# Writing out VectorE's program of the dense stage over all groups

### What does this kernel compute?

```python
edge_index = jnp.stack([src, dst])
h = jnp.maximum(_layernorm(x, axis=-1), 0.0)
x = x + _L0_gnn_ref(h, edge_index, ...)   # two attention convolutions, 4 heads
h = jnp.maximum(_layernorm(x, axis=-1), 0.0)
x = x + _L1_gnn_ref(h, edge_index, ...)   # two SAGE convolutions, 128 -> 256 -> 128
h = jnp.maximum(_layernorm(x, axis=-1), 0.0)
x = x + _L2_gnn_ref(h, edge_index, ...)   # two GCN convolutions and an embedding of 16 rates
h = jnp.maximum(_layernorm(x, axis=-1), 0.0)
x = x + _L3_gnn_ref(h, edge_index, edge_type_16, ...)   # 16 relations out of 8 bases
return x
```

### What does the change do?

VectorE's walk over the periods no longer uses the hardware loop: a Python loop emits all 53 periods with constant turn numbers. The steps, their order, their waits and their signals stay the same, and the other engines keep `walk`.

```diff
                 else:
                     step(100 * late + q, i, u, P)
+
+    def walk_written_out(step):
+
+        for n in range(NG + SPAN - 1):
+            period(n // CHAINS + 1, n % CHAINS, step)
 
     def walk(eng, step):
 
...
                     add(last, u, xr[u][:wd, :, :], wd).then_inc(out_ready[u].sem, 1)
 
-            walk(dve, step)
+            walk_written_out(step)
 
         @block.gpsimd
```

### What did one profiled run look like?

How to read it: one execution, slowest core, us unless ns; L and a number is a source line. 1 busy time by engine, 2 the same in 40 slices (tenths; PEclk the granted TensorE clock), 3 DMA queues, 4 the chain that set the end, 5 groups by cost and what they waited for, 6 DMA issues and landing times. The chain is left out here.

```text
span 4401.0 us, 72013 instructions
## 1 busy us (share of the span) xinstructions
PE 3631.9 (83%) x19261; PEld 2537.6 (58%) x19261; DVE 3137.8 (71%) x8009; ACT 2396.0 (54%) x5541; POOL 2905.4 (66%) x2636
## 2 busy tenths in 40 slices
PE   2999999999995888688897998775656667779997
PEld 2777778888873555455554555553334456445554
DVE  4888888999974999699993332555654445679997
ACT  2787778888863888466662222443333334334443
POOL 2777777777764888466656541776767777565565
PEclk9999999999997999899998999677877667899998
DMA  2676665555542333355555663665536444444443
GB/s 56 175 189 186 180 177 195 192 195 192 196 169 80 116 110 113 116 183 180 179 162 191 190 188 111 206 197 155 151 107 197 141 140 149 155 77 81 85 81 45
DMA packets 362408, 658.79 MB, mean 150 GB/s; under 512 B 75406, under 2 KB 139587, under 8 KB 362236
## 3 DMA queue, kind: packets, MB, share of 16 engines
q1 hardware_dynamic: 220876, 453.63, 32.0%
q0 software_dynamic: 91968, 113.47, 13.4%
q10 hardware_dynamic: 49392, 89.94, 5.5%
HBM read 300.04 MB, written 359.48 MB: 150 GB/s over the span
## 5 line engine op out<-in xcount | busy, mean ns | idle before, releaser
L1388 POOL DMA_INDIRECT sage_rows<-table,kept_src_rows x392 | 383.7, 979 | 283.6 <-issue 111.1
L1388 POOL DMA_INDIRECT gcn_rows<-table,kept_src_rows x392 | 391.4, 999 | 139.0 <-issue 119.2
L2059 POOL DMA_INDIRECT out_x<-relational_total,relational_add_row x196 | 316.2, 1613 | 214.2 <-DMA out_x<-relational_total,relational_add_row 137.0
L707 PE MATMUL dense_bank<-dense_w_lr,dense_g_f 128*128 128x128 f32 (+1 forms) x3136 | 369.1, 276 | 12.8 <-ACT dense_g_f L778 7.7
L707 PEld LDWEIGHTS dense_bank<-dense_w_lr,dense_g_f 128*128 128x128 f32 (+1 forms) x3136 | 359.9, 192 | 15.5 <-ACT dense_g_f L778 8.7
L2135 ACT ACTIVATE relational_weighed<-relational_low,relational_coef 128x128 f32<-128x128 f32 x784 | 218.9, 376 | 198.1 <-PE relational_low L2100 198.1
L319 ACT ACTIVATE dense_h<-dense_xr,dense_norm_shift,dense_norm_scale 128x128 f32<-128x128 f32 (+1 forms) x784 | 311.2, 481 | 1.1 <-DVE dense_norm_shift L296 1.1
L1417 DVE TENSOR_TENSOR_SCAN sage_sums<-run_mask,sage_sums,sage_bank 128x512 f32<-128x512 f32 (+1 forms) x98 | 125.4, 1280 | 227.2 <-PE sage_bank L336 223.7
L904 POOL DMA_INDIRECT row_of_node<-kept_slot_rows,kept_put_rows x196 | 195.1, 995 | 107.9 <-DVE dense_rate_b L837 58.1
L336 PE MATMUL gcn_bank<-gcn_ident,gcn_rows 128*128 128x128 f32 x392 | 80.6, 342 | 219.4 <-DVE gcn_rows L1405 219.3
L273 DVE BATCH_NORM_STATS2 dense_norm_stats<-dense_xr 128x6 f32<-128x128 f32 x1176 | 241.0, 278 | 28.7 <-issue 27.0
(11 more groups left out here) (294 smaller groups left out, 10417.1 us busy)
## 6 DMA issues: line engine op xcount, KB each, us to landing
table<-dense_h SPq DMA_DIRECT2D x144, 512.0 KB
table<-dense_tab SPq DMA_DIRECT2D x144, 512.0 KB
attend_x_row<-slots_x_rows SPq DMA_DIRECT2D x98, 256.0 KB, 2.9
table<-attend_row SPq DMA_DIRECT2D x98, 256.0 KB
sage_x_f<-slots_x_f SPq DMA_DIRECT2D x98, 256.0 KB, 3.5
table<-sage_row ACTq DMA_DIRECT2D x98, 256.0 KB
slots_x_f<-sage_next_x ACTq DMA_DIRECT2D x98, 256.0 KB
gcn_own<-table SPq DMA_DIRECT2D x98, 256.0 KB, 2.8
```

Of the source, the lines that this page charges most:

```text
L707: ins = pe.matmul(bank[u][:wd, j, :], g[:, j, :wd], w_lr[:, c, side * D:(side + 1) * D], start=(c == 0), stop=(c == 1))
L1388: pl.indirect_dma_start(self.rows[u][:, t, :], None, self.table, bass.IndirectOffsetOnAxis(ap=self.idx[:, self.ph.down(i, u), t:t + 1], ax ...
L2059: pl.indirect_dma_start(out, bass.IndirectOffsetOnAxis(ap=add_row[u][:, t:t + 1], axis=0), total[u][:, t, :], None, compute_op=ALU.add).th ...
```

### How long did it take before?

| what | value |
|---|---|
| timed median | 4420.08 us |
| span of the profiled execution | 4401.0 us |
| TensorE busy, whole span | 3631.9 us (83%) |
| VectorE busy, whole span | 3137.8 us (71%) |
| ScalarE busy, whole span | 2396.0 us (54%) |
| GpSimd busy, whole span | 2905.4 us (66%) |
| from 800 to 1000 us, inside the dense stage | TensorE 199.56, VectorE 182.34, ScalarE 164.75, GpSimd 153.34 us busy |

### Faster or slower?

New time over old: 0.9954, so close to no change.

Written out, the kernel takes 4387.59 us (median of 20 runs, 4377.31 to 4394.4) against 4405.31 us of the kernel before (20 runs, 4393.63 to 4427.31): a ratio of 0.9954 with a 95% interval from 0.9944 to 0.9965, which is 17.7 us less, or 15 to 25 us by the interval. The profiled execution after has a span of 4377.3 us, the one before of 4401.0 us.

What follows compares the result with a forecast made beforehand. The prediction took TensorE to bound the dense stage wherever VectorE's loop ends do not hold it up. Three slow turns gave 9.1 + 7.3 + 6.9 = 23.3 us, nearly all kept: 4420.1 - 22 = 4398 us, range 4376 to 4424 us.

Steps and rivals of the forecast that it cites:

- the jump back waits for its code: VectorE's loop ends in the dense stage: unexplained idle stretches, up to 6.7 us each, are the jump back refetching loop code.
- The term of 23.3 us: First half of dense stage: three turns of 106.0, 104.2 and 103.8 us against 96.9 us undisturbed, 9.1 + 7.3 + 6.9 us.
- Behind data traffic: First half of dense stage: loop code is fetched again behind scatters and stores that load the DMA engines (share 0.68 against 0.52).
- No gain in the second half: Second half of dense stage: stretches under about 1 us, TensorE has work queued, so removing them is worth nothing.
- Straight code that comes late: VectorE's written-out code: late fetches of 2.6 us in each of 25 loaded periods would give 4462 us; slower by over 0.5%: 0.07.
- ScalarE's and TensorE's own loops would show in VectorE's place: Their kept loops' own refetch may be hidden by VectorE's wait, losing part of the gain; called likelier than late straight code.
- Nearly all reaches the end: Stages after the dense stage only start earlier, so nearly all of 23.3 us reaches the end, as 22 us.

### Why was the prediction right, and where it was off?

- **The main cause.** VectorE's hardware loop ran dry at the end of each turn, and in the first half of the stage, while GpSimd scatters slot numbers (the loaded half; the second is the quiet one), long enough to stop TensorE, which bounds the stage. In the profiled execution before, the five periods behind those loop ends were 1.4, 4.3, 7.5, 6.3 and 4.3 us too long; written out, all are 24.64 to 24.81 us, and the stage fell from 1190.2 to 1166.2 us. With the loop kept for turns 8 to 12 alone the stage took the same 1166.1 us. With the loop kept for turns 2 to 7 alone the kernel had no gain in time (ratio 1.001, interval 0.9992 to 1.0029), though the stage took only 1172.6 us in its one profiled execution; that stays unexplained.
- **That the jump back waits for its code: borne out in part.** At each of the ten loop ends of the profiled execution one packet of instructions comes in shortly ahead of VectorE's next step, which follows 1.0 to 1.4 us behind the packet's end in the quiet half and 1.5 to 4.0 us behind it in the loaded one. The queue of these packets has 131 in the program with the loop and 105 without. The Trainium skill, "Runtime: NRT & Kernel Launch", section "Instruction fetch mechanics", says that code is fetched ahead only in sequence and that a taken branch to code outside the current window stalls for a DMA fetch. The trace agrees in where VectorE stands: for 0.45 to 1.21 us at quiet loop ends, 2.27 to 6.69 us at loaded ones, and nowhere over 0.3 us between 200 and 1400 us of the straight program, where a packet that took 2.3 us held up nothing. What makes a loaded stretch long is only partly seen: at one of the five ends the packet itself took 2.8 us, at the other four 0.3 to 0.5 us, and most of those stretches lay behind its end.
- **The term of 23.3 us, from three turns of 104 to 106 us against 96.9 us: the right size, in part by luck.** The stage fell by 24.0 us against the profiled execution before and by 23.1 us against the mean of three. Two errors of about 5 us cancelled in it: against the 98.6 us that four periods under the scatters now take, the three turns were only 7.4 + 5.6 + 5.2 = 18.2 us too long. The rest, 1.4 + 4.3 = 5.7 us, lay behind the loop ends before and after them, which the prediction had put at a microsecond or so.
- **"Behind data traffic", by scatters and stores: too wide.** With the scatters of slot numbers left out, no loop end took more than 1.9 us, the turns lasted 97.1 to 97.6 us, and the loads and stores went on at 195 GB/s. Then writing out was worth 1.5 us (1158.8 against 1157.3 us). So the scatters are needed for the long stretches, and loads and stores alone do not make them; scatters without stores were not tried.
- **No gain in the second half: right.** There the same four periods take 96.90 us with the loop and 97.10 us without; gaps of about a microsecond are swallowed by the work that TensorE has queued. Under load, too, a stretch of 2.08 us cost it only 0.18 us.
- **Straight code that comes late: did not happen.** The only unexplained stretches of the written-out program between 200 and 1400 us are three of 0.3 us. That ScalarE's and TensorE's own loops would show in VectorE's place did not happen either: with those loops kept, every period of the first half lasts 24.6 to 24.8 us.
- **Nearly all reaches the end: not settled.** Of 23 to 24 us in the stage 17.7 us were timed, with an interval from 15 to 25 us. The parts behind the stage differ by up to 18.6 us between executions, so a loss of 5 us there can be neither shown nor ruled out. The predicted 22 us less came out as 17.7 us. That is 0.46% and so within half a per cent, to which the prediction gave 0.45, a little less than the 0.48 for a larger gain. The predicted time of 4398 us is 10 us too high because the kernel before has a median of 4405.31 us over 20 runs, not the 4420.08 us of the first three, which is 14.8 us less, while the gain is 4.3 us smaller.

### What carries over to other kernels?

In a trace, look for idle time of cause "issue" that comes back at one place in every turn of a hardware loop, and ask whether the bounding engine idles or loses its clock just behind it: here only those loop ends were worth writing out. What a loop end costs depended on what the DMA engines did at that moment, here on scatters of single words, and on the work that the bounding engine had queued: stretches of 2 us were nearly free, while 6.69 us lengthened the period by 7.5 us and 5.70 us by 6.3 us, the lower clock included. Writing out the part of the walk that runs under the load was enough.

### What was unexpected of the hardware?

- In the quiet turns a packet of 8 KB of code (1.07 MB in 131 packets) took 0.3 to 0.8 us and a loop end cost VectorE 0.45 to 1.90 us in three executions of the kernel before; under the scatters a loop end took 1.85 to 7.10 us, though each turn moves about the same amount of data (106.0 us at 182 GB/s and 96.9 us at 196 GB/s are both 19 MB). Small scattered writes delayed the restart far more than bulk data did. On which queue or memory it waits was not tried, and most of the delay lies outside the transfer of the code.
- TensorE pays twice for such a stretch: after 4.90 us of idleness its granted clock was 0.52 for the next 3.5 us, and four matmuls took 3.68 us instead of 1.88 us.
- The scatters cost the stage something else as well: a period lasts 24.64 us with them and 24.25 us without them, with VectorE's program written out in both.
